# Routing two batches at a time, and the projection's bias on VectorE instead of GpSimd

**Trace summary.** How to read it: one execution, slowest core, us unless ns; L and a number is a source line. 1 busy time by engine, 2 the same in 40 slices (tenths; PEclk the granted TensorE clock), 3 DMA queues, 4 the chain that set the end, 5 groups by cost and what they waited for, 6 DMA issues and landing times.

```text
span 536.4 us, 16966 instructions
## 1 busy us (share of the span) xinstructions
PE 452.1 (84%) x4265; PEld 384.5 (72%) x4265; DVE 427.1 (80%) x1604; ACT 339.4 (63%) x910; POOL 403.5 (75%) x800
## 2 busy tenths in 40 slices
PE   4768799998999999999999999999788776586660
PEld 3556688887788888888888879887566565464550
DVE  6448788998999999999999999998776666477660
ACT  1252777787878777878787878786646632454440
POOL 5331567888788999998999898999746777577774
PEclk9987999999999999999999999998978955779885
DMA  3044555554544355444455444444416124755520
GB/s 89 3 124 133 150 158 140 148 165 141 147 130 137 118 142 156 138 127 136 123 146 150 137 125 136 124 140 126 131 42 156 55 84 138 194 161 143 152 75 11
DMA packets 63366, 67.50 MB, mean 126 GB/s; under 512 B 35139, under 2 KB 54351, under 8 KB 63314
## 3 DMA queue, kind: packets, MB, share of 16 engines
q1 hardware_dynamic: 56402, 53.92, 36.3%
q0 software_dynamic: 6336, 12.47, 7.0%
q10 hardware_dynamic: 576, 0.53, 0.3%
HBM read 40.46 MB, written 26.48 MB: 125 GB/s over the span
## 4 chain that ended last, share of the span: by engine, by line
PE 43%; DVE 14%; issue 10%; DMA 9%; SPq 9%; POOL 6%; DVEq 4%; ACT 2%; POOLq 0%; ACTq 0%
DMA K<-splits 8%; SPq L418 7%; PE ps L1217 7%; PE ps L1399 4%; DVEq L332 3%; PE ps L1282 3%; PE ps L1295 3%; PE ps L1410 3%; DVE nmax L841 3%; PE ps L1270 3%; PE ps L1268 3%; PE ps L1266 3%; PE ps L1244 3%; DVE expert L1060 2%; DMA splits<-parts 2%
## 5 line engine op out<-in xcount | busy, mean ns | idle before, releaser
L612 ACT ACTIVATE P<-ps 126x378 f32<-126x378 f32 x256 | 123.9, 484 | 39.6 <-PE ps L1284 39.0
L841 DVE TENSOR_REDUCE nmax<-ps 126x3 f32<-126x378 f32 x256 | 136.6, 546 | 10.1 <-PE ps L1270 10.1
L505 POOL TENSOR_SCALAR_AFFINE_SELECT P<-P 126x252 f32<-126x252 f32 x256 | 103.7, 415 | 32.5 <-ACT P L612 30.8
L571 POOL DMA_INDIRECT out_dram<-y,tile_in x70 | 70.2, 1002 | 25.9 <-issue 16.8
L563 POOL DMA_INDIRECT bins<-rec,slot x64 | 67.0, 1046 | 18.4 <-issue 12.5
L1282 PE MATMUL ps<-Q,K 99*126 99x252 bf16 x256 | 74.0, 289 | 0.0
L1266 PE MATMUL ps<-K,Q 96*126 96x126 bf16 x256 | 60.7, 237 | 14.4 <-DMA K<-splits 11.6
L1270 PE MATMUL ps<-causal,ident_bf 126*126 126x252 bf16 x256 | 71.9, 281 | 0.0
L1268 PE MATMUL ps<-K,Q 96*126 96x252 bf16 x256 | 71.7, 280 | 0.0
L1399 PE MATMUL ps<-tT,expert 128*128 128x128 f32 x140 | 38.8, 367 | 29.1 <-DVE expert L1060 24.6
L1284 PE MATMUL ps<-Q,K 99*126 99x126 bf16 x256 | 56.2, 220 | 0.0
(11 more groups left out here) (176 smaller groups left out, 1320.4 us busy)
## 6 DMA issues: line engine op xcount, KB each, us to landing
splits<-parts SPq DMA_DIRECT2D x96, 126.0 KB, 2.5
Q<-splits SPq DMA_DIRECT2D x96, 126.0 KB
K<-splits SPq DMA_DIRECT2D x96, 126.0 KB
tile_in<-bins SPq DMA_DIRECT2D x70, 129.0 KB, 2.3
xt<-in_x_dram SPq DMA_DIRECT2D x32, 128.0 KB, 2.9
out_dram<-y,tile_in POOLq DMA_INDIRECT x70, 2.3
experts<-in_L_ffn_W_dram SPq DMA_DIRECT2D x2, 512.0 KB
bins<-rec,slot POOLq DMA_INDIRECT x64
```

Source lines behind the costliest of these rows:

```text
L505: g.affine_select(out=diag, in_=diag, compare_op=ALU.is_ge, fill=0.0, base=0, pattern=[[0, 2], [1, HALF]], channel_multiplier=-1).then_inc ...
L571: g.indirect_dma_start(out.rearrange("b t u -> (b t) u"), bass.IndirectOffsetOnAxis(ap=tile_in[:, t % RING, IDCOL:REC].bitcast(I32), axis= ...
L612: a.activation(P[0:HALF, hd, :], ps[0:HALF, TRN + hd % 2, 0:TRI], ACT.Exp).then_inc(exp_sb, 1)
L841: v.tensor_reduce(nmax[0:HALF, b.r % 2, :, 0, hd], ps[0:HALF, NAT + hd % 2, 0:TRI].rearrange("p (c s) -> p c s", c=3), AX.X, ALU.max, nega ...
```

**Starting point.**

| | before |
|---|---|
| time, median of 3 | 537.97 us |
| profiled execution | 538.13 us |
| its span | 536.4 us |
| TensorE matmul busy | 452.1 us (84%) |
| VectorE busy | 427.1 us (80%) |
| GpSimd busy | 403.5 us (75%) |
| ScalarE busy | 339.4 us (63%) |

**Task.**

```python
h = _L0_tok_ref(x, L0_tok_W, L0_tok_b)                       # (32, 252, 128)
h = h + _L0_attn_ref(_layernorm(h), w_qkv, w_out, b_out, gamma, beta)
xt = _layernorm(h).reshape(-1, 128)
logits = xt @ Wr + br
probs = softmax(logits)
G, idx = max(probs, axis=-1), argmax(probs, axis=-1)
y = G * (relu(xt @ W1[idx] + b1[idx]) @ W2[idx] + b2[idx])
out = h + y
```

**Modification.** The routing operations work on 32 values per partition (two batches of two halves) and run only in the steps whose batch has an odd number; an even batch waits for its partner. The rank counts of four halves come from five matmuls with growing width. GpSimd scatters a batch one step later than before, except for the last one. The sum of residual and projection bias moves from GpSimd to VectorE. The helper `pair(b)` names the pair of a batch, and `by_pairs` in VectorE's step lists all twelve stages that now run every other step; the other stages of the list are widened like the ones shown.

```diff
+    PAIRS = NB // 2
...
         b_r_sb = sb("b_r_sb", [128, E])
-        lg = sb("lg", [128, 2, E])
+        lg = sb("lg", [128, 4, E])
 
         W_COLS = 3 * D + 1
...
+        RANK = TRI + 4 * E
...
 
+        def pair(b):
+
+            return Row(b.k, b.r // 2, b.unroll // 2)
+
+        def closes_pair(b):
+            return b.r % 2 == 1
+
+        def pair_slots(m):
+            return slice(2 * (m.r % 2), 2 * (m.r % 2) + 2)
+
...
 
-            def add_bias(b):
-
-                wait(pool, base_part, b, per=2)
-                if isinstance(b.k, int) and b.n == 0:
-                    pool.wait_ge(s_setup, 1)
-                g.tensor_tensor(base[0:HALF, b.ap, :, :].rearrange("p a c u -> p (a c u)"),
-                                base_h[0:HALF, b.r % 2].rearrange("p c u -> p (c u)"),
-                                o_bias[0:HALF].rearrange("p c u -> p (c u)"), ALU.add).then_inc(base_sb, 1)
...
                 if n == 0:
-                    wait(pool, slot_sb, b)
-                    wait(pool, gate_sb, b)
+                    wait(pool, slot_sb, pair(b), rows=PAIRS)
+                    wait(pool, gate_sb, pair(b), rows=PAIRS)
                     wait(pool, id_sb, b)
                     wait(pool, z3_sb, b, per=2)
...
@@ -574,7 +578,7 @@
                                      oob_is_err=False).then_inc(y_out[c], 16)
 
             def step(i):
-                b, u, q = i.lag(4), i.lag(5), i.lag(7)
+                b, u, q = i.lag(4), i.lag(5), i.lag(8)
                 for hd in range(HEADS):
                     if hd == 1 and i.live():
                         norm_factors(i)
@@ -584,13 +588,13 @@
                         scatter(q, 0)
                     if hd == 5 and q.live():
                         scatter(q, 1)
+                    if hd in (4, 6) and isinstance(i.k, int) and i.n == NB + LAST - 1:
+                        scatter(i.lag(7), hd // 2 - 2)
                     if hd == 6 and i.lag(6).live():
                         record_id(i.lag(6))
                     if hd == 7:
                         if u.live():
                             norm_factor2(u)
-                    if hd == 4 and i.lag(1).live():
-                        add_bias(i.lag(1))
                     if isinstance(i.k, int) and i.n >= WIDE_STEP - 1 and hd % 2:
                         t = step_tile(i.n, hd) - 3
...
@@ -689,9 +693,12 @@
                                  bias=neg_mz2[0:HALF, c, n:n + 1], scale=rstd2[0:HALF, c, n:n + 1]).then_inc(z3_sb, 1)
 
             def logit_exp(b):
-                wait(act, ldiff_sb, b)
-                wait(act, lsum_sb, b.lag(2))
-                a.activation(lexp[0:HALF, b.r % 2], ldiff[0:HALF, b.r % 2], ACT.Exp).then_inc(lexp_sb, 1)
+                if not closes_pair(b):
+                    return
+                m = pair(b)
+                wait(act, ldiff_sb, m, rows=PAIRS)
+                wait(act, lsum_sb, m.lag(2), rows=PAIRS)
+                a.activation(lexp[0:HALF, m.r % 2], ldiff[0:HALF, m.r % 2], ACT.Exp).then_inc(lexp_sb, 1)
 
             def tile_copy(t):
...
@@ -937,64 +944,81 @@
             def logit_bias(b):
                 wait(dve, lg_ps, b)
                 wait(dve, nat_ps, b.lag(-4), per=HEADS, upto=7)
-                v.tensor_tensor(lg[0:HALF], ps[0:HALF, NAT, TRI:TRI + 2 * E].rearrange("p (c e) -> p c e", e=E),
-                                b_r_sb[0:HALF, None, :].to_broadcast([HALF, 2, E]), ALU.add).then_inc(lg_sb, 1)
+                v.tensor_tensor(lg[0:HALF], ps[0:HALF, NAT, TRI:TRI + 4 * E].rearrange("p (c e) -> p c e", e=E),
+                                b_r_sb[0:HALF, None, :].to_broadcast([HALF, 4, E]), ALU.add).then_inc(lg_sb, 1)
 
...
+                wait(dve, first_sb, m, rows=PAIRS)
+                wait(dve, rank_ps, m.lag(2), rows=PAIRS)
+                v.tensor_tensor(onehot[0:HALF, m.r % 2], hit[0:HALF], first[0:HALF, :, None].to_broadcast([HALF, 4, E]),
                                 ALU.is_equal).then_inc(onehot_sb, 1)
 
+            def add_bias(b):
+
+                wait(dve, base_part, b, per=2)
+                if isinstance(b.k, int) and b.n == 0:
+                    dve.wait_ge(s_setup, 1)
+                v.tensor_tensor(base[0:HALF, b.ap, :, :].rearrange("p a c u -> p (a c u)"),
+                                base_h[0:HALF, b.r % 2].rearrange("p c u -> p (c u)"),
+                                o_bias[0:HALF].rearrange("p c u -> p (c u)"), ALU.add).then_inc(base_sb, 1)
+
             def exp_sum(b):
-                wait(dve, lexp_sb, b)
-                v.tensor_reduce(lsum[0:HALF], lexp[0:HALF, b.r % 2], AX.X, ALU.add).then_inc(lsum_sb, 1)
+                m = pair(b)
...
             def record_gate(b):
-                wait(dve, lsum_sb, b)
-                v.reciprocal(rec[0:HALF, b.r % 4, :, GATE], lsum[0:HALF]).then_inc(gate_sb, 1)
+                m = pair(b)
+                wait(dve, lsum_sb, m, rows=PAIRS)
...
             def positions(b):
-                wait(dve, rank_ps, b)
+                m = pair(b)
+                wait(dve, rank_ps, m, rows=PAIRS)
                 wait(dve, nat_ps, b.lag(-5), per=HEADS, upto=3)
-                wait(dve, slots_moved, b.lag(1))
-                v.tensor_tensor(pos[0:HALF], ps[0:HALF, NAT, TRI:TRI + 2 * E].rearrange("p (c e) -> p c e", e=E),
-                                next_slot[0:HALF, None, :].to_broadcast([HALF, 2, E]), ALU.add).then_inc(pos_sb, 1)
+                wait(dve, slots_moved, m.lag(1), rows=PAIRS)
+                v.tensor_tensor(pos[0:HALF], ps[0:HALF, NAT, RANK:RANK + 4 * E].rearrange("p (c e) -> p c e", e=E),
+                                next_slot[0:HALF, None, :].to_broadcast([HALF, 4, E]), ALU.add).then_inc(pos_sb, 1)
 
             def own_position(b):
-                wait(dve, pos_sb, b)
-                v.tensor_tensor(next_slot[0:HALF], ps[0:HALF, NAT, TRI + 2 * E:TRI + 3 * E], next_slot[0:HALF],
+                m = pair(b)
+                wait(dve, pos_sb, m, rows=PAIRS)
+                v.tensor_tensor(next_slot[0:HALF], ps[0:HALF, NAT, RANK + 4 * E:RANK + 5 * E], next_slot[0:HALF],
                                 ALU.add).then_inc(slots_moved, 1)
-                v.tensor_tensor(pos_own[0:HALF], pos[0:HALF], onehot[0:HALF, b.r % 2], ALU.mult).then_inc(own_sb, 1)
+                v.tensor_tensor(pos_own[0:HALF], pos[0:HALF], onehot[0:HALF, m.r % 2], ALU.mult).then_inc(own_sb, 1)
 
             def slot_sum(b):
-                wait(dve, own_sb, b)
+                wait(dve, own_sb, pair(b), rows=PAIRS)
                 v.tensor_reduce(slot_f[0:HALF], pos_own[0:HALF], AX.X, ALU.add).then_inc(slotf_sb, 1)
 
             def slot_number(b):
-                wait(dve, slotf_sb, b)
-                v.tensor_copy(slot[0:HALF, b.r % 4, :], slot_f[0:HALF]).then_inc(slot_sb, 1)
+                m = pair(b)
+                wait(dve, slotf_sb, m, rows=PAIRS)
+                v.tensor_copy(slot[0:HALF, pair_slots(m), :], slot_f[0:HALF].rearrange("p (s c) -> p s c", c=2)).then_inc(slot_sb, 1)
 
             chain = [0]
 
...
@@ -1088,7 +1112,7 @@
             def tile_step(n, hd):
                 if n == PLAN_STEP:
                     if hd == 1:
-                        dve.wait_ge(slots_moved, KNOWN)
+                        dve.wait_ge(slots_moved, KNOWN // 2)
                         plan_tiles(0, SURE)
                     if hd == 2:
...
@@ -1125,16 +1149,19 @@
                     if isinstance(i.k, int):
                         tile_step(i.n, hd)
 
+                by_pairs = (logit_bias, logit_max, logit_diff, hits, first_hit, one_expert, exp_sum, record_gate,
+                            positions, own_position, slot_sum, slot_number)
+
                 def turn(*work):
                     for stage, b, *rest_of in work:
-                        if b.live():
+                        if b.live() and (stage not in by_pairs or closes_pair(b)):
                             stage(b, *rest_of)
 
                 t = i.lag(-1)
                 if filling(i):
                     if i.n == 0:
                         turn((normalise, i, 0), (normalise, i, 1))
-                    turn((phase_differences, t), (third_parts, j), (tokens, t), (token_stats, t), (token_moments, t))
+                    turn((phase_differences, t), (third_parts, j), (add_bias, j), (tokens, t), (token_stats, t), (token_moments, t))
                     if i.n < 2:
                         turn((normalise, t, 0), (normalise, t, 1))
                     turn((first_rest, i))
@@ -1147,7 +1174,7 @@
                 tiles(1)
                 turn((row_max, n, 2), (positions, q), (own_position, q))
                 tiles(2)
-                turn((slot_sum, q), (row_max, n, 3), (slot_number, q), (normalise, i, 0), (normalise, i, 1))
+                turn((slot_sum, q), (add_bias, j), (row_max, n, 3), (slot_number, q), (normalise, i, 0), (normalise, i, 1))
                 tiles(3)
                 turn((prob_sums, u), (divide, u), (row_max, n, 4))
...
```

(83 more changed lines are left out.)

1 line of the change is left out of this document (added).

**After the run.** The kernel now needs 0.59% more time.

| | before | after |
|---|---|---|
| time, median of 16 runs each | 536.66 us | 538.69 us |
| ratio, with its 95% interval | 1 | 1.0059 (1.0032 to 1.0086) |
| profiled execution | 538.13 us | 540.29 us |
| its span | 536.4 us | 538.6 us |
| TensorE matmul busy | 452.1 us | 449.3 us |

A forecast was written before the change was run, and what follows sets the result against it. The prediction took VectorE, GpSimd and TensorE as nearly tied in the steady steps. Saving 0.25 us in 30 steps gives 7.5 us, less about 1 us for the later scatter: 531.5 us, range 523 to 539.

The forecast's parts named there:

- the cost of the later scatter: Before the first expert tiles: a batch's rows leave one step later, so the first tile loads wait, about 1 us lost.
- the gain of the steady steps: In the steps before the expert tiles: 0.25 us saved in each of 30 steps, 7.5 us in all.
- VectorE's term: VectorE's steady step: paired routing saves 1.0 us, the bias adds about 0.44 us; net from about 11.4 to 10.8 us.
- The mean doesn't decide alone: Steady steps: VectorE is lumpy, 9.7 us in even and 11.9 in odd steps, with only two score banks decoupling it from TensorE.
- unaveraged pair of 22.6 us: Two steady steps without averaging: 11.9 plus about 10.7 us, against 23.0 before; 0.2 us a step, 6 us in all.
- The way to a slower end: Odd steps' stacks land later, TensorE loses 0.5 us a pair, first tiles wait 2 us: 543 us; slower by over 0.5%, chance 0.12.

**Why the prediction was wrong.**

The forecast was 531.5 us, 6.5 us below the 537.97 us known then; the change is 0.6% slower, about 3 us. The range (523 to 539) held the median of 538.69 us, but the side was wrong. Two terms of the sum failed: the cost of the later scatter, and the gain of the steady steps.

**The main cause of the outcome: the scatter that the first tile loads wait for came a step later.** The tiles are blocks of 128 routed records, loaded from the bins in DRAM once batch 25's records are there. With two batches routed together, GpSimd scatters every batch one step later, and the first tile loads wait for the scatter of batch 25. TensorE, which takes its work in fixed order, stood 4.38 us at the first tile, with the scores behind it in order following at once after. With this one scatter put back in its old step the kernel took 534.67 us, 0.9998 of the kernel before, where the change had 1.0059: 3.3 us, with an error of some 2.7 us; the wait was gone, and the three steps behind the first tile took 27.0 us instead of 31.4 us (26.4 us before). The prediction priced this step at "about 1 us". It named the mechanism, and took the size without asking how far the loads already were from being in time. In the kernel before the loads were issued at 399.31 us, after a wait of 3.2 us for VectorE's row numbers; in the changed one at 399.02 us, after a wait of 6.2 us for the scatter, although that pipeline was nearly 4 us ahead.

**The steady steps gave 0.05 to 0.11 us each, not 0.25.** This is the other mis-sized term. The engines were relieved about as forecast: VectorE's busy time fell from 10.90 to 10.40 us a step, by 0.50 where 0.6 us were forecast, and GpSimd's from 10.33 to 9.47 us, by 0.86 (0.73 forecast). The two parts of VectorE's term were both too large and nearly cancelled: routing in pairs alone took off 0.69 us, not 1.0, and the bias added 0.19 us, not 0.44, although the routing instructions of a pair last 2.3 us together (2.4 forecast) and the bias 429 ns. VectorE's instructions overlap, 13.3 us of durations in 10.9 us of busy time before, so a duration is not what its removal saves. But the step went only from between 11.40 and 11.46 us down to 11.35 us. The forecast of 0.25 us a step came from each engine's own work, with steps without routing as fast as TensorE or GpSimd at 10.7 us; the starting value of 11.4 us for VectorE and GpSimd was the step itself, where they were busy 10.9 and 10.3 us. What failed is this step: between the engines run rings of waits, each engine waiting for the other and once around as long as a step, that no engine's sum shows.

- The first ring goes from VectorE's second moments over eight GpSimd operations and a causal mask, the last of them `rstd`, and from VectorE's normalise back to the second moments. In the steps without routing at their start VectorE waited up to 1.2 us for `rstd`, 10.1 us in 250. Pairs with the bias left on GpSimd took another 0.19 us of work off VectorE's step, and it became waiting: 13.3 us. With three GpSimd operations moved out of the ring the wait was gone and the light steps fell from 10.9 to 10.0 us, but the heavy ones grew from at most 12.05 to over 12.6 us.
- The second ring goes over the row maxima, the third parts and their transfers to DRAM and back: 9.6 us from third parts to scores and 11.2 us around. With the first ring shortened the step stayed at 11.33 us and TensorE's wait for the stacks grew from 4.2 to 7.3 us; with the stacks started 0.73 us later the step grew to 11.52 us.
- VectorE's own work is the third limit, in the steps that route. The bias alone moved to VectorE raised the step from 11.40 to 11.66 us.

In all eight kernels the step stayed between 11.33 and 11.66 us. I take this as several limits close together (two rings, VectorE, and in the kernel before GpSimd, which from 200 to 300 us waited for no engine), so that taking work off two of them gives little; how far apart they lie was not measured. That GpSimd's own load was a limit before is argued from its rows and from the run that shortened the ring in the kernel before and gained nothing (1.0024); it was not isolated.

**"The mean doesn't decide alone"** was right. The prediction expected light and heavy steps in turn. The step of VectorE's division alternates between 10.88 and 11.6 to 12.05 us after the change, where it was 11.4 to 11.5 us before, but for one. The prediction's unaveraged pair of 22.6 us is close to the 22.7 us measured. Its figure for before, 23.0 us, was too high: it came from counting maxima over a stretch that begins with slower steps (11.7 us up to 204 us), and two of the even steps behind them take 22.8 us. Half of the 0.4 us a pair that it forecast without averaging was in that difference.

**The way to a slower end** was in the prediction, as 2 us for the later scatter and stacks that land later in odd steps. The first part came true and cost more; the second did not, as TensorE's wait for the stacks was 4.2 us after and 4.4 us before. Its 543 us don't follow from its parts: 0.5 us in each of 15 pairs and 2 us make 547 us. Its chance of 0.12 was too small for a mechanism that could be read off the diff.

What stays open: with the scatter put back the steady gain should leave the kernel 1 to 3 us faster than before, and the timed runs (0.9998, half width 0.4%) can't show this. And moving the three GpSimd operations in the changed kernel saved 5.5 us (0.9957 of the kernel before) with the late scatter still in it and TensorE still standing 3.6 us at the first tile. Its steady steps were no shorter; 2.4 us of the gain lie between batches 24 and 28 in the profiled executions, and what shortened these is not known.

**What to carry to other kernels.**

When work is deferred by a step, look for the one place where a later phase waits for the last item of it: in the steady part nothing waited for the deferred work here, at the seam it cost 3.3 us, and the last item can be sent ahead of the rest. In a tuned pipeline, don't only add up engines: follow the waits between engines around once and add up the ring, since relief of an engine is worth only the distance to the next limit. And take the step's length from two starts of one instruction in the settled stretch, not from a count over a window.

**What the runs showed of the hardware.**

A small GpSimd operation took three and a half times as long when a VectorE operation with two SBUF inputs ran beside it. In the kernel before, `neg_m` of the second norm mostly came before VectorE's subtraction of `rest` (676 ns, both inputs in SBUF, the memory on the chip) and `var_e` during it; after the change `neg_m`, later by its wait, met it, and `var_e` mostly no longer. Durations in ns, minimum, median, maximum:

```profile
L539 POOL TENSOR_SCALAR neg_m<-mv x32: 181/191/717, 76.2 to 431.9; 126x2 f32<-126x2 f32 x32
```

```profile
L540 POOL TENSOR_SCALAR var_e<-mv x32: 191/658/726, 77.0 to 432.2; 126x2 f32<-126x2 f32 x32
```

```profile
L543 POOL TENSOR_SCALAR neg_m<-mv x32: 182/660/746, 76.5 to 433.9; 126x2 f32<-126x2 f32 x32
```

```profile
L544 POOL TENSOR_SCALAR var_e<-mv x32: 191/191/525, 77.3 to 434.2; 126x2 f32<-126x2 f32 x32
```

The same operation on two elements has a median of 191 or of 658 to 660 ns. Instance by instance, the 25 `var_e` of before that overlap the subtraction took 520 to 730 ns, the 7 others 190 to 260 ns. This agrees with the Trainium skill, page "SBUF — State Buffer", section "Who interferes with whom", by which a VectorE instruction with two SBUF inputs contends with a GpSimd instruction that reads SBUF. It lengthens the ring by nearly 0.5 us a step, in both kernels.
